# Who makes the first four lifts, when the first loads are issued, and where TensorE's tail code lies

### What is the reference?

```python
x = x + xattn(_layernorm(x), ctx_2048, mask)      # q = rmsnorm(x) @ wq.T, k = ctx @ wk.T, 16 heads, gate * (attn @ v @ wo.T)
def ffn(x):
    x_norm = layer_norm(x, in_gamma, in_beta)
    thought = x_norm[:, -1, :] @ agg_w + agg_b
    for _ in range(4):
        t = layer_norm(thought, pn_gamma, pn_beta)
        t = gelu(t @ d1_w + d1_b)
        thought = thought + (t @ d2_w + d2_b)
    broadcast = (thought @ bc_w + bc_b)[:, None, :]
    gate = sigmoid(x @ gate_w + gate_b)
    return layer_norm(x + gate * broadcast, out_gamma, out_beta)
x = x + ffn(_layernorm(x))
```

### What does the change do?

Four things. The first lifts of group 0 are shared out: VectorE makes 0 and 3, ScalarE 1, GpSimd 2, each with a semaphore of its own, and ScalarE does the tanh of the last gate tile behind the squares of sequence 0; the last gate products are placed between the first turns in other portions. VectorE raises the last two gate tiles after sequences 2 and 3 and no longer after 0 and 1. TensorE's program is written twice behind the flag, once with the tail code first and all that follows in sequence, once with the full code; its warm-up has eight products. SyncE issues `vecs`, wk, the first context rows, x, ident, wq and pick ahead of the jump; the full program loads its own context over them.

```diff
-HEAT = 6
+HEAT = 8
...
+        def lift_operands(s):
+            return (gates_of(0, s), bc_half[:, :, s].unsqueeze(2).to_broadcast([P, KD, L]))
...
             sp.dma_start(mask_any[:, :], a["mask"][:, 0:HEAD_ROWS]).then_inc(mask_loaded, 16)
+            sp.dma_start(vecs[:, :, :], a["vecs"]).then_inc(vecs_loaded, 16)
             load_w("wk", wk)
+            load_ctx(tail, 0)
+            for b in range(GB):
+                load_x(b, 1, x_first_loaded[b])
+            sp.dma_start(ident[:, :], a["ident"]).then_inc(ident_loaded, 16)
+            load_w("wq", a_raw)
+            sp.dma_start(pick[:, :], a["pick"]).then_inc(pick_loaded, 16)
 
             def attend(geo):
-                load_ctx(geo, 0)
-                for b in range(GB):
-                    load_x(b, 1, x_first_loaded[b])
-                sp.dma_start(ident[:, :], a["ident"]).then_inc(ident_loaded, 16)
-                load_w("wq", a_raw)
-                sp.dma_start(vecs[:, :, :], a["vecs"]).then_inc(vecs_loaded, 16)
-                sp.dma_start(pick[:, :], a["pick"]).then_inc(pick_loaded, 16)
+                if geo.full:
+                    sp.wait_ge(ctx_loaded, 16)
+                    load_ctx(geo, 0)
                 load_mask_row(geo)
...
-            branch(pe, tail_part, full_part)
-            pe.wait_ge(filled, 2)
+            def steps_and_output():
+                pe.wait_ge(filled, 2)
...
-            gate_products(3, 29, 9)
+                gate_products(3, 29, 6)
...
             def back(g, s):
                 i = GB * g + s
-                pe.wait_ge(lifted, i + 1)
+                if is_first(g):
+                    pe.wait_ge(first_lifted[s], 1)
+                else:
+                    pe.wait_ge(lifted, i - GB + 1)
...
-                if is_first(g) and s == 0:
-                    gate_products(3, 38, 10)
+                if is_first(g) and s < 2:
+                    gate_products(3, 35 + 6 * s, 6 + s)
...
+            pe.wait_ge(flag_set, 1)
+            seen = pe.value_load(flag[0:1, 0:1], min_val=0, max_val=1)
+            with pe.If(seen < 1):
+                tail_part()
+                steps_and_output()
+            with pe.Else():
+                full_part()
+                steps_and_output()
...
             def raise_gate(g, s):
...
-                c.then_inc(lifted, 1)
+                c.then_inc(first_lifted[s] if is_first(g) else lifted, 1)
 
             def measure_out(g, s):
-                if not (isinstance(g, int) and i >= NG * GB - 2):
+                if not (isinstance(g, int) and (i < 2 or i >= NG * GB - 2)):
                     raise_gate(g + (s + 2) // GB, (s + 2) % GB)
...
             act.wait_ge(bc_ready, 1)
-            raise_gate(0, 0)
             raise_gate(0, 1)
             keep_gate(NG - 1, 2)
-            keep_gate(NG - 1, 3)
             for s in range(GB):
                 measure_out(0, s)
+                if s == 0:
+                    keep_gate(NG - 1, 3)
...
             dve.wait_ge(bc_ready, 1)
+            for b in (0, 3):
+                dve.tensor_tensor(lift[:, b, :, :], *lift_operands(b), ALU.mult).then_inc(first_lifted[b], 1)
...
                 output(0, s)
-                if s < 2:
-                    raise_gates(NG - 1, s + 2, s + 3)
+                if s >= 2:
+                    raise_gates(NG - 1, s, s + 1)
...
+            pool.wait_ge(gate_raised, KD * NG - 2)
+            pool.wait_ge(bc_ready, 1)
+            pool.tensor_tensor(lift[:, 2, :, :], *lift_operands(2), ALU.mult).then_inc(first_lifted[2], 1)
             each_out(pool, out_stage)
```

More of the change, by code:

```diff
@@ L277, in xattn_ffn @@
         bc_done, bc_ready = sem("bc_done"), sem("bc_ready")
+        first_lifted = [sem(f"first_lifted{b}") for b in range(GB)]
         (lifted, back_done, o_ready, o_minus_ready, o_squares_ready, o_var_ready, o_rstd_ready,
@@ L528, in project_k @@
                         [(wk[:, k, m * P:(m + 1) * P], ctx_cols(geo, k)) for k in range(KD)],
-                        [(w_loaded["wk"], 16), (ctx_loaded, 16 * i + 16)], first, last, bank)
+                        [(w_loaded["wk"], 16), (ctx_loaded, 16 * (i + (2 if geo.full else 1)))], first, last, bank)
             def project_v(geo, i, c, first=0, last=None, bank=None):
@@ L849, in full_part @@
                     gate(0, m)
-            branch(pe, tail_part, full_part)
-            pe.wait_ge(filled, 2)
[L855 to L875, removed]
-                    for k in range(KD):
[L877 to L964, removed]
@@ L967, in _ @@
[L967 to L988, removed]
-            pe.wait_ge(th_ready, 1)
-            pe.transpose(ps_pt[:, 1, 0:P], thought, ident[:, :]).then_inc(tht_done, 1)
-            gate_products(3, 22, 4)
@@ L993, in _ @@
-            pe.wait_ge(w_loaded["bc"], 16)
-            pe.wait_ge(tht_ready, STEPS + 2)
-            in_strips(ps_s[:, 0, :], [(th_t[:, k, :], bc[:, k, :]) for k in range(KD)]).then_inc(up_done, 1)
-            gate_products(3, 26, 3)
-            pe.wait_ge(up_kept, 2 * STEPS + 1)
-            pe.transpose(ps_pv[:, 0:P], hid[:, 0:P], ident[:, :]).then_inc(bc_done, 1)
-            gate_products(3, 29, 9)
-            def back(g, s):
-                i = GB * g + s
-                pe.wait_ge(lifted, i + 1)
-                if is_first(g):
-                    if s >= 2:
-                        pe.wait_ge(kept["fg"], KD * NG + s - 3)
-                else:
-                    pe.wait_ge(out_ready, i - GB + 1)
-                for k in range(KD):
-                    t = pe.transpose(back_bank[s][0:L, k * P:(k + 1) * P], lift[:, s, k, :], ident[:, :])
-                t.then_inc(back_done, 1)
-                if is_first(g) and s == 0:
-                    gate_products(3, 38, 10)
@@ L1017, in _, with gate_products, turn_thought, spread_mean @@
-            each_out(pe, back)
+            def steps_and_output():
+                pe.wait_ge(filled, 2)
+                parts_of_gate = 3 * KD
+                later = {2: 19, 3: 10}
+                def gate_products(n, first, count):
+                    for i in range(first, first + count):
+                        m, j = divmod(i, parts_of_gate)
+                        if j == 0:
+                            pe.wait_ge(kept["fg"], KD * n + m - 1)
+                            pe.wait_ge(tr2_used, GB * n + GB)
+                        lhs, rhs = in_parts(fg_h, fg_l, *x2_parts(n), m)[j]
+                        mm = pe.matmul(ps_mm[m % 2][:, 0:GL], lhs, rhs, start=(j == 0), stop=(j == parts_of_gate - 1))
+                        if j == parts_of_gate - 1:
+                            mm.then_inc(done["fg"], 1)
+                def turn_thought(i):
+                    wait_apart("pe", pe, th_normed, i + 1)
+                    if i:
+                        t = pe.transpose(ps_pt[:, 1, 0:P], normed_strips, ident[:, :])
+                    else:
+                        for k in range(KD):
+                            t = pe.transpose(ps_pt[:, 1, k * 32:k * 32 + B], th_norm[:, k * P:(k + 1) * P],
+                                             ident[0:B, 0:B])
+                    t.then_inc(tht_done, 1)
+                def spread_mean(i):
+                    pe.wait_ge(th_mv_made, i + 1)
+                    pe.matmul(mean_all, spread, th_mv[:, 0:1], start=True, stop=True).then_inc(th_mean_done, 1)
+                def spread_var(i):
+                    pe.wait_ge(th_spread_made, i)
+                    pe.matmul(var_all, spread, th_spread[:, :], start=True, stop=True).then_inc(th_var_done, 1)
+                def carry_in(i):
+                    if i:
+                        pe.wait_ge(th_kept, i)
+                    for j in range(KD):
+                        pe.matmul(ps_s[32 * j:32 * j + 32, 1, 0:P], ident[:, 32 * j:32 * j + 32], carry, start=True,
+                                  stop=False)
+                def in_strips(bank, parts, fresh=True):
+                    for n, (t, w) in enumerate(parts):
+                        for j in range(KD):
+                            mm = pe.matmul(bank[32 * j:32 * j + 32, 0:P], t, w[:, j * P:(j + 1) * P], start=(fresh and n == 0),
+                                           stop=(n == len(parts) - 1))
+                    return mm
+                def think(s):
+                    n, half = 2 + s // 2, s % 2
+                    turn_thought(s + 1)
+                    if half == 0:
+                        turn_x2(n, 0)
+                        turn_x2(n, 1)
+                    else:
+                        gate_products(n, later[n], 4)
+                    pe.wait_ge(tht_ready, s + 2)
+                    for k in range(KD):
+                        for j in range(FJ):
+                            mm = pe.matmul(ps_s[32 * j:32 * j + 32, 0, :], th_t[:, k, :], d1[:, k, j * D:(j + 1) * D],
+                                           start=(k == 0), stop=(k == KD - 1))
+                    mm.then_inc(up_done, 1)
+                    if half == 0:
```

(87 more changed lines are left out.)

### Where does the old version spend its time?

One profiled execution on the slowest core, in us unless ns is written; L12 is line 12 of the kernel. 1 busy time (PEld: TensorE's weight loads), 2 busy tenths in 40 slices (PEclk: granted clock), 3 DMA queues, 4 the chain that ended last, 5 costly groups with the idle time before them and its releaser, 6 DMA issues.

```text
span 395.7 us, 8827 instructions
## 1 busy us (share of the span) xinstructions
PE 350.0 (88%) x3431; PEld 287.2 (73%) x3432; DVE 258.3 (65%) x526; ACT 178.8 (45%) x384; POOL 117.1 (30%) x125
## 2 busy tenths in 40 slices
PE   1999989999999999999999999889999999993541
PEld 0587877799789789888779988789976677582320
DVE  1767889407899353989552988957147444138996
ACT  1285654541654431366451266741232222149892
POOL 1310534071434030243311242622000100017784
PEclk9999999999999999999999999999999999997555
DMA  7964040000020000010000003073790000101333
GB/s 222 333 180 112 6 182 2 0 2 2 0 76 2 2 1 0 0 44 31 0 0 2 0 2 108 2 301 127 269 383 4 2 2 2 43 2 43 89 98 104
DMA packets 7173, 27.48 MB, mean 69 GB/s; under 512 B 1286, under 2 KB 1670, under 8 KB 5598
## 3 DMA queue, kind: packets, MB, share of 16 engines
q1 hardware_dynamic: 7134, 26.96, 20.2%
HBM read 23.65 MB, written 3.28 MB: 68 GB/s over the span
## 4 chain that ended last, share of the span: by engine, by line
PE 52%; DVE 16%; ACT 12%; issue 11%; POOL 4%; DMA 2%; SPq 1%; DVEq 0%; ACTq 0%; POOLq 0%
PE ps_mm L494 29%; PE ps_mm L866 5%; PE ps_heads L947 4%; PE ps_heads L628 3%; PE ps_heads L922 3%; DVE kv_arena L1537 3%; DVE probs_t L1535 3%; DVE probs_t L1545 2%; ACT kv_arena L1129 2%; ACT kv_arena L1086 2%; PE ps_pv L642 2%; ACT kv_arena L1120 2%; DVE kv_arena L1899 2%; ACT c_arena L1363 2%; PE ps_heads L614 1%
## 5 line engine op out<-in xcount | busy, mean ns | idle before, releaser
L1968 POOL TENSOR_TENSOR kv_arena<-kv_arena,probs_t 100x720 f32<-100x720 f32 x32 | 45.6, 1427 | 76.8 <-DVE probs_t L1550 75.6
L1120 ACT ACTIVATE kv_arena<-kv_arena 100x720 f32<-100x720 f32 x32 | 25.6, 801 | 62.1 <-DVE kv_arena L1537 62.1
L494 PE MATMUL ps_mm<-c_arena,wkv_arena 128*128 128x360 f32 x128 | 43.9, 482 | 0.0
L1936 POOL TENSOR_TENSOR ctx_l<-c_arena,ctx_h 128x384 fp32r<-128x384 f32 (+5 forms) x24 | 16.0, 695 | 56.2 <-ACT ctx_h L1097 56.2
L494 PEld LDWEIGHTS ps_mm<-c_arena,wkv_arena 128*128 128x128 f32 x128 | 23.2, 194 | 12.0 <-issue 2.4
L1545 DVE TENSOR_REDUCE probs_t<-kv_arena 100x8 f32<-100x720 f32 x32 | 28.7, 897 | 4.0 <-ACT kv_arena L1120 4.0
L1535 DVE TENSOR_REDUCE probs_t<-ps_heads 100x8 f32<-100x720 f32 x32 | 28.9, 902 | 3.7 <-PE ps_heads L614 3.6
L1056 ACT ACTIVATE t_arena<-ps_mm,half_gate_b 128x400 f32<-128x400 f32 x16 | 9.5, 593 | 45.8 <-PE ps_mm L866 26.7
L1537 DVE TENSOR_TENSOR kv_arena<-ps_heads,probs_t 100x720 f32<-100x720 f32 x32 | 29.1, 908 | 1.1
L1558 DVE SCALAR_TENSOR_TENSOR t_arena<-t_arena,ps_mm 128x400 f32<-128x400 f32 x16 | 9.1, 570 | 30.2 <-PE ps_mm L494 30.2
L628 PE MATMUL ps_heads<-ident,kv_arena 100*90 100x100 f32 x256 | 27.4, 249 | 0.8 <-DVE kv_arena L1537 0.4
(11 more groups left out here) (208 smaller groups left out, 869.6 us busy)
## 6 DMA issues: line engine op xcount, KB each, us to landing
w_arena<-in_d SPq DMA_DIRECT2D x2, 2048.0 KB, 8.5
kv_arena<-in_d SPq DMA_DIRECT2D x2, 2048.0 KB, 11.5
out<-kv_arena SPq DMA_DIRECT2D x16, 200.0 KB
c_arena<-in_ctx_tail SPq DMA_DIRECT2D x4, 720.0 KB, 5.1
x<-in_x SPq DMA_DIRECT2D x1, 2400.0 KB
wkv_arena<-in_wk SPq DMA_DIRECT2D x1, 1024.0 KB, 5.9
a_arena<-in_wq SPq DMA_DIRECT2D x1, 1024.0 KB, 11.1
stage<-in_wv SPq DMA_DIRECT2D x1, 1024.0 KB, 11.2
```

The source lines that it names most:

```text
L494: mm = pe.matmul(ps_mm[bank][0:rows, 0:cols], lhs, rhs, start=(n == 0), stop=(n == len(mats) - 1))
L1120: act.activation(w, w, ACT.Exp, scale=SCALE).then_inc(raised, 1)
L1936: s = pool.tensor_tensor(low, raw, high.bitcast(F32), ALU.subtract)
L1968: pool.tensor_tensor(w, w, inv, ALU.mult).then_inc(divided, 1)
```

### What were the times without the change?

| | before |
|---|---|
| median of 3 runs | 397.73 us (397.53 to 398.26) |
| the profiled execution | 397.6 us, span 395.7 us |
| mean granted clock of TensorE | 0.956 |
| busy: TensorE, VectorE, ScalarE, GpSimd | 88%, 65%, 45%, 30% |
| the chain that ended last | TensorE 52%, VectorE 16%, ScalarE 12%, issue 11%, GpSimd 4% |
| DMA | 27.48 MB, mean 69 GB/s |

### What was expected?

The prediction took the kernel as a chain of stages with TensorE about 90% busy in between. It summed 397.7 - 1.7 (head) - 2.2 (output) = 393.8, kept back 0.2, and forecast 394.0 us, range 392.4 to 396.2.

### Did it help?

Faster: a run takes 0.53% less time than it did.

| | before | after |
|---|---|---|
| median of 7 runs | 397.96 us (397.53 to 398.37) | 395.67 us (395.15 to 397.12) |
| ratio to before | | 0.9947, 95% interval 0.9934 to 0.9960 |
| profiled execution, span | 397.6 us, 395.7 us | 395.15 us, 393.3 us |
| mean granted clock | 0.956 | 0.957 |

The account below looks back on a forecast made before the run.

Parts of the forecast that it names:

- The output stage: From near 351 us: lifts shared out and the last tanh moved start the squares sooner, gaining 2.2 us (1.2 to 2.6).
- The head: First 25 us: loads issued sooner land sooner, so the query products come 1.7 us sooner (0.8 to 2.6).
- TensorE's jump: After the flag: TensorE's 4.96 us wait read as its jump to tail code; warm-up some 4 us sooner without it.
- a slow clock: First 16 key products in the head: about 1.1 us of their 6.01 us laid to TensorE's slow clock.
- carried through nearly whole: Between head and output stage: TensorE about 90% busy and stages chained, so nearly all of the 1.7 us reaches the end.
- The way to lose that was named: TensorE's doubled program and end jump: late instruction fetch, one more wait of about 5 us, giving 398.8 us; slower, chance 0.04.

Follow-up runs that it names:

- The head part: Changed kernel with lifts, last tanh and gate products as in the kernel before: 399.01 us against 397.62 (1.0027), measured again 397.90 against 397.90 (1.0011).
- the wait cut to 0.70 us: The head part alone, with four gate products moved ahead of the thought's turn: 397.74 us against 397.89 for the kernel before (1.0006).

### Why was the prediction right in its outcome and wrong about the head?

The measured 395.67 us lies in the forecast range of 392.4 to 396.2 us, and 1.7 us above the forecast 394.0. The kernel became faster by 2.1 us (ratio 0.9947, interval 0.9934 to 0.9960) because of the output part: with the four lifts shared out, the last tanh placed behind the first square and the last gate products in new portions, and nothing else changed, the kernel took 395.45 us against 397.62 (0.9952), all of the gain.

- **The output stage was forecast to give 2.2 us by starting the first square near 354.1 us, the second near 356.5 and the third near 358.8.** The mechanism was right: they started at 354.14, 356.08 and 358.16 us, VectorE's first lift took 0.57 us and let TensorE turn it back 0.70 us sooner (352.10 against 352.80 us), and the second square waited for the last tanh, as forecast. That tanh was no sooner than before (355.59 against 355.30 us), as it hangs on TensorE's gate products; the gain is that two of ScalarE's lifts and its first square no longer stand between it and the second square. That the end fits so well is in part luck: the forecast had the third square 2.2 us sooner and handed that on whole, while it came 2.84 us sooner and the last one 2.34, so 0.5 us was lost on the way, and no run shows where. VectorE's second lift took 1.23 us, and VectorE's own next step, the sum of the first row, began 1.02 us behind the start of TensorE's turn instead of 0.79.
- **The head was forecast to give 1.7 us at the query products.** It gave 0.87 us (22.68 against 23.55 us). The forecast rightly made the split of wq the limit and TensorE's jump not: TensorE was 4.1 us sooner, then waited 1.76 us for the context rows and 1.27 us for the split. (The forecast put 1.1 us of the first key products before to a slow clock; single ones did take twice as long, 0.94 us instead of 0.47, but the granted clock reads 1.00 there, and nothing in the sum rests on it.) Mis-sized was how much sooner loads land that are issued sooner, put at 1.7 us. The context rows landed 1.1 us sooner, and wq, issued 2.6 us earlier, landed only about 0.7 us earlier, 13.0 instead of 11.1 us behind its issue; the other 0.2 us is that the norm table, for which the split had waited last, was there long before. The forecast's reading that the DMA engines were 70 to 90% busy from 2 us on understates the trace before, whose busy share in windows of 2 us was 0.87 to 0.96 from 2 to 10 us. The loads issued behind wq are not to blame: with these held back it still landed 13.0 us behind its issue. The norm table ahead of the large loads is a small part: with the table issued behind wq, wq landed at 17.6 us instead of 18.0. In the run with the later loads held back, wq was the last large load in flight between 14 and 16 us, and the DMA engines then moved only 150 GB/s at a busy share of 0.46, which reads as if some of them had finished and others not. The Trainium skill, "DMA: Bandwidth & Descriptors", section "Why a DMA increments its semaphore by 16 and not by 1", says that a transfer is spread over up to 16 engines that finish independently and counts as landed with the last; the share of 0.46 fits that, but which engine lags and why stays open.
- **The gain of the head was forecast to be carried through nearly whole.** This step failed, and with the mis-sized landing of wq it is why the forecast was 1.7 us too low. Of the 0.87 us nothing was left when the thought's first row landed: VectorE had it at 284.37 us against 284.40 before. TensorE's gate products ended 0.9 us sooner and TensorE then waited 1.41 us for that row instead of 0.54. The row's path runs through SyncE, which first issues eight bias rows and the load of agg, and the path lost there what it had gained. The first four bias rows took 2.61 us to issue instead of 1.72 (the second four 1.82 instead of 2.09), and the copy took 5.02 us behind the 1 MB of agg instead of 4.77. The 0.89 us by which the first four were longer lie in a single issue, of 1.31 us instead of 0.42. In all six traces with the early loads and the bias rows ahead of the copy one of the four issues took 1.31 to 1.78 us, and in each a packet of 0.02 MB moved on a queue that carries instructions, within 0.3 us of its start; in the two traces with the late loads and the same order that packet came only after 283 us, behind the row copy. So the likely cause is that the change moved the place where SyncE's own program is fetched to ahead of the row copy; no run tests it. With agg and the copy issued ahead of the bias rows the changed kernel turned the thought at 285.46 instead of 286.91 us and took 393.81 us against 397.62 (0.9912); the packet then came behind the issue of the copy as well. The trace before showed the risk: its chain of waits ran over the copy, and TensorE already waited 0.54 us for the row, so that a shift of TensorE alone could only lengthen the wait.
- **The way to lose that was named, TensorE's doubled program fetched late for about 5 us, didn't come.** No such wait is in the trace of the changed kernel. The head part has other costs that the prediction didn't have. Alone it took 399.01 us against 397.62 when first measured and 397.90 against 397.90 the second time, with 9 of 20 executions at 398.9 us or above (before: 2 of 58). One cost is small: in its two profiled executions the thought was turned 0.26 and 0.38 us later than before, behind SyncE's long issue. The other is TensorE's clock. In two traces with a wait of 1.58 and 1.85 us ahead of the thought's turn the granted clock was 0.63 and 0.61 between 288 and 292 us; in three with 1.41, 1.54 and 1.71 us, and in all with less, it was 1.00, so the length of the wait alone doesn't decide. In the first of the two the clock stood at half for 3 us, and of the 1.8 us by which its span was longer 1.5 us were lost in that stretch. The Trainium skill, "TensorE: Matmul & The Clock Gate", section "What's actually happening", says that a gate passes all or half of the pulses by how busy the array has been; the trace agrees with the two levels, as it reads 0.50 inside the stretch and 1.00 ahead of it and behind it.
- **What is shown of that loss and what isn't.** With agg and the row copy issued first, and so no wait, the head part took 396.60 us against 397.90 (0.9979, interval 0.9962 to 0.9997): that the row's path turns the head start into a loss is shown. That the clock at half makes the long times is seen in one trace of the head part alone and one of the changed kernel with the norm table behind wq; with the wait cut to 0.70 us 3 of 10 executions were still above 398.9 us, and they have no trace.

### What carries over to other kernels?

A head start is worth only what the next join of two paths lets through: before adding it to a sum, look down the chain of waits for the first point where TensorE waits for something that didn't move, here a 32 KB copy queued behind nine other issues. An edit that lengthens such a wait can be worse than nothing, since the clock behind it may fall, as in two of the five traces here with a wait above 1.4 us. Moving issues about can also move the place where an engine's program is fetched, so look at the instruction queue when one issue out of several equal ones is long. At the start of a serial stage, taking the first pieces of work off the engine that sets the rhythm gained 2.8 us here by the second piece, of which 2.3 us reached the end.

### What did the runs show of the hardware that was not expected?

- The first 16 key products took 5.08 us in four traces with the early loads, 5.40 us in one, and 6.53 or 6.77 us in three, behind waits of 1.48 to 1.86 us, 0.35 us, and 1.68 to 2.08 us. In one of the last three the column of the granted clock shows it (0.64 between 10 and 12 us, 0.51 between 12 and 14). In the other two it reads 1.00, though single products took up to 0.94 us instead of 0.47, so that column doesn't show every slow stretch. The query products began 0.1, 0.3 and 0.6 us later in these three than in the changed kernel.
- Out of eight equal issues of 16 KB one took 1.3 to 1.8 us instead of 0.42 where a packet moved on the instruction queue beside it, in six traces of six.
- Of two equal VectorE products of 128x400 f32 the first took 0.57 us and the second 1.23 us, with GpSimd working on one of its own (1.16 us) beside both. Whether GpSimd slowed the second, no run separates.
- With a 10 KB table at the head of the queue the 720 KB of context rows took 7.4 us from issue to landing, with it behind them 6.5 us: 0.9 us for 10 KB.
